# Attention of the layers in quarter tiles: 64x32 score tiles, probabilities turned by VectorE

### What does this kernel compute?

```
q, k, v = split(shift_tokens(x) @ Wqkv)          # 16 heads of 64
q, k = l2norm(q) * qs, l2norm(k) * ksc           # then the rotary turn of both
sim = q @ k.T * 8, in windows of 32 queries against 64 keys, masked
x = softmax(sim) @ v @ Wo + x
x = (a * gelu(gate)) @ W2 + b2 + x               # a, gate = layernorm(shift(x)) @ W1 + b1
```

### What was edited?

The layout of the attention and the order of the steps change; the other stages do not.

- Queries lie in `q_t` like the keys, without zeros. `heads_turn` and `heads_keep` make four whole copies of 128 partitions and 512 columns.
- `score` makes 64 products for an item, each with 64 rows (one head), 32 columns (one window of queries) and 64 moving columns, in two parts of 32. Odd and even heads go to two banks, so `mask_in` and the softmax have one bank each and no reuse within an item.
- `prob_turn` is one VectorE transpose in blocks of 32x32; the eight transposes of TensorE and both copies are gone.
- `attend` makes eight products of 32 rows by 512 columns, four quarters of the rows (the windows) and two key blocks that add up in PSUM. ScalarE makes all four copies.
- `halve` is new on GpSimd: it adds the two halves of each head's squares, and `norm2` sums 32 instead of 64.
- The banks are dealt out anew (the output of `attend` shares its banks with the scores and the turned heads) and `STEPS` is another order.

```diff
+    def halve(pool, g, n, u, side):
+        done(pool, g, "squared%d squared%d" % (2 * side, 2 * side + 1))
+        done(pool, g - 1, "sq_summed%d" % side)
+        whole = by_half(qk_sq[:, side * INNER:(side + 1) * INNER])
+        nc.gpsimd.tensor_tensor(half_of(side), whole[:, :, 0, :], whole[:, :, 1, :], ALU.add)...
...
-    scores = bank[4]
+    scores = (bank[2], bank[3])
...
+        done(act, g - 1, "shifted%d" % r)
+        done(act, g + SCORED_AT - ATTENDED_AT - 1, "y_kept%d" % r)
...
-        for hpp, w2, hpl in product(range(HP // 2), range(2), range(2)):
+        done(pe, g, "heads_kept%d heads_kept%d" % (2 * part, 2 * part + 1))
+        for hp, r, w in product(range(4 * part, 4 * part + 4), range(2), range(4)):
+            rows, first = slice(64 * r, 64 * r + 64), w * WIN
             ins = nc.tensor.matmul(
+                scores[r][first:first + WIN, hp * DH:(hp + 1) * DH],
+                q_t[rows, u, hp, first:first + WIN],
+                k_t[rows, u, hp, first:first + 2 * WIN], start=False, stop=True,
...
+    def prob_turn(dve, g, n, u):
+        done(dve, g, "probs")
+        done(dve, g - 1, "attended")
+        nc.vector.transpose(prob_t[:, :, :, :].rearrange("p k h q -> p h k q"),
+                            prob[:, u, :, :].rearrange("p r (h k j) -> p (r h) k j", k=2, j=WIN))...
...
+    y_banks = (bank[2], bank[3], bank[4], bank[5])
+    def attend(pe, g, n, u):
+        done(pe, g, "turned keys_kept")
+        done(pe, min(g + ATTENDED_AT - SCORED_AT, NITEM - 1), "shifted0 shifted1")
+        done(pe, min(g + ATTENDED_AT - TURNED_AT, NITEM - 1), "heads_kept2 heads_kept3")
+        for kb, w in product(range(2), range(4)):
+            rows = slice(w * WIN, (w + 1) * WIN)
+            ins = nc.tensor.matmul(y_banks[w][:, :], x_keys[rows, g % 3, kb, :],
+                                   prob_t[rows, kb, :, :].rearrange("p h q -> p (h q)"), start=(kb == 0), stop=(kb == 1))
...
+        "tensor": [(f_var, 8), (project, 4, 1), (attend, 7), (project, 4, 2), (project, 4, 3), (fill, 6, 6), (fill, 7, 4),
+                   (f_up, 8, "f_gates"), (heads_turn, 5, 0), (heads_turn, 5, 1), (out, 7, 0), (out, 7, 1), (f_up, 8,
+                   "f_values"), (out, 7, 2), (heads_turn, 5, 2), (heads_turn, 5, 3), (out, 7, 3), (f_down, 8), (score, 5, 0),
+                   (score, 5, 1), (f_centre, 7), (project, 3, 0), (keys_turn, 3)],
+        "scalar": [(square, 4, 1), (tables, 8, "gelu_and_others"), (keys_keep, 4, act_copy), (y_keep, 7, act_copy, 2), (y_keep,
+                   7, act_copy, 3), (y_keep, 7, act_copy, 1), (y_keep, 7, act_copy, 0), (square, 4, 2), (f_gelu, 8), (square, 4,
+                   3), (mask_in, 5, 1), (mask_in, 5, 0), (heads_keep, 5, act_copy, 0), (heads_keep, 5, act_copy, 1), (tables, 8,
+                   "natural_log_exp_and_others"), (heads_keep, 5, act_copy, 2), (heads_keep, 5, act_copy, 3), (norms, 4),
+                   (f_square, 7), (square, 3, 0), (f_std, 7), (exps, 5)],
+        "vector": [(f_hidden, 5), (norm2, 1, 0), (prob_turn, 3), (norm2, 1, 1), (residual, 4), (f_out, 5), (tops, 2, 0), (tops,
+                   2, 1), (shift, 2, 0), (shift, 2, 1), (cross, 0, 0), (cross, 0, 1), (f_norm, 4), (sums, 2), (cross, 0, 2),
                    (cross, 0, 3)],
+        "gpsimd": [(tail, 3), (halve, 1, 0), (probs, 3), (halve, 1, 1), (rope, 1, 0), (rope, 1, 1), (rotary_next, 2), (unit, 1,
+                   0), (unit, 1, 1)],
     }
-    DEEPEST = 5
+    DEEPEST = 8
```

More of the change, by code:

```diff
@@ L1698, in unit @@
                                 ALU.mult).then_inc(S["rotated%d" % side], 1)
-    def turn_bank(u, i):
-        return bank[2 + (u + i) % 2]
+    turn_banks = (bank[4], bank[5])
+    PARTS_TURNED = (0, 2, 1, 3)
     def keys_turn(pe, g, n, u):
         done(pe, g - NBLK, "xa_ready")
[L1709 to L1712, removed]
+        done(pe, g - 1, "keys_kept")
+        done(pe, g - KEYS_AHEAD - 1, "xb_ready")
+        for kb in range(2):
+            first = blk(n).start + (kb - 1) * WIN
+            ins = nc.tensor.transpose(bank[7][:, (1 + kb) * D:(2 + kb) * D], x_a[:, first:first + BLK], ident[:, :])
         ins.then_inc(S["keys_turned"], 1)
@@ L1728, in heads_turn @@
         else:
-            done(pe, g, "q_kept%d0 q_kept%d1" % (j - 2, j - 2))
+            done(pe, g, "heads_kept%d" % (i - 2))
         for m in range(4):
-            ins = nc.tensor.transpose(turn_bank(u, 1 + j)[:, m * P:(m + 1) * P],
+            ins = nc.tensor.transpose(turn_banks[i % 2][:, m * P:(m + 1) * P],
                                       qk_rot[:, u, (4 * j + m) * P:(4 * j + m + 1) * P], ident[:, :])
[L1733 to L1741, removed]
@@ L1788, in shift @@
[L1788 to L1797, removed]
+        ins.then_inc(S["scored%d" % part], 1)
@@ L1817, in probs @@
                           ALU.mult).then_inc(S["probs"], 1)
[L1822 to L1849, removed]
@@ L1980, in fill @@
         if g == NITEM - 1:
-            keep_busy(nc, pe, k.mask[:, 0, :], scores, times)
+            keep_busy(nc, pe, k.mask[:, 0, :], bank[0], times)
+    TURNED_AT, SCORED_AT, ATTENDED_AT = 2, 2, 3
+    KEYS_AHEAD = 3
     STEPS = {
-        "tensor": [(attend, 4, 0), (heads_turn, 2, 0), (f_up, 5, "f_gates"), (fill, 5, 4), (heads_turn, 2, 1), (attend, 4, 1),
-                   (f_up, 5, "f_values"), (fill, 5, 4), (score, 3, 1), (out, 4, 0), (f_down, 5), (fill, 5, 4), (out, 4, 1), (project, 0, 0),
-                   (project, 0, 1), (out, 4, 2), (heads_turn, 2, 2), (out, 4, 3), (heads_turn, 2, 3), (keys_turn, 1),
-                   (project, 0, 2), (f_centre, 4), (prob_turn, 3, 0), (project, 0, 3), (prob_turn, 3, 1), (f_var, 4), (fill, 4, 6),
-                   (score, 2, 0)],
@@ L1995, in layers_stage @@
-        "vector": [(f_norm, 5), (y_keep, 4, dve_copy, 0, 0), (shift, 3, 0), (norm2, 1, 1), (f_hidden, 5), (shift, 3, 1),
-                   (f_out, 5), (sums, 3), (cross, 0, 0), (cross, 0, 1), (residual, 4), (norm2, 0, 0), (cross, 0, 2),
+        "tensor": [(f_var, 8), (project, 4, 1), (attend, 7), (project, 4, 2), (project, 4, 3), (fill, 6, 6), (fill, 7, 4),
+                   (f_up, 8, "f_gates"), (heads_turn, 5, 0), (heads_turn, 5, 1), (out, 7, 0), (out, 7, 1), (f_up, 8,
+                   "f_values"), (out, 7, 2), (heads_turn, 5, 2), (heads_turn, 5, 3), (out, 7, 3), (f_down, 8), (score, 5, 0),
+                   (score, 5, 1), (f_centre, 7), (project, 3, 0), (keys_turn, 3)],
@@ L2012, in tensor @@
         pe.wait_ge(*k.mixed)
-        pe.wait_ge(S["layer_init"], 4)
+        pe.wait_ge(S["layer_init"], 3)
         pe.wait_ge(S["vo_kept"], VO_PARTS)
-        nc.tensor.matmul(scores[:, :], k.ident_bf[:, :], k.mask[:, 0, :], start=True, stop=True).then_inc(S["mask_room"], 1)
+        for room in scores:
+            ins = nc.tensor.matmul(room[:, :], k.ident_bf[:, :], k.mask[:, 0, :], start=True, stop=True)
+        ins.then_inc(S["mask_room"], 1)
         steps(pe, "tensor")
```

117 lines of the change are left out of this document (64 added, 53 removed).

### What does the profiler show before the change?

How to read it: one execution, slowest core, us unless ns; L and a number is a source line. 1 busy time by engine, 2 the same in 40 slices (tenths; PEclk the granted TensorE clock), 3 DMA queues, 4 the chain that set the end, 5 groups by cost and what they waited for, 6 DMA issues and landing times.

```text
span 790.0 us, 16636 instructions; the slowest of 8 cores (783.0 to 790.0 us)
## 1 busy us (share of the span) xinstructions
PE 737.2 (93%) x5941; PEld 537.4 (68%) x5946; DVE 588.8 (75%) x1025; ACT 621.6 (79%) x1190; POOL 445.5 (56%) x274
## 2 busy tenths in 40 slices
PE   8667999998887799999999999999999999999986
PEld 2334778777652477777777777777777777777864
DVE  3797332587649888888888888888888888888442
ACT  5675747786436589889899988998998899899873
POOL 2676011468657875666865576666656686655410
PEclk9998999999889999999999999999999999999999
DMA  6911200002720010003100130013000200000000
GB/s 180 311 63 39 68 1 2 0 2 78 215 88 0 2 55 1 2 16 82 47 2 2 57 87 2 2 55 89 2 1 2 82 2 1 2 1 2 2 1 18
DMA packets 13974, 32.86 MB, mean 42 GB/s; under 512 B 3340, under 2 KB 5932, under 8 KB 12356
## 3 DMA queue, kind: packets, MB, share of 16 engines
q1 hardware_dynamic: 13892, 31.79, 13.3%
HBM read 27.26 MB, written 4.52 MB: 40 GB/s over the span
## 4 chain that ended last, share of the span: by engine, by line
PE 75%; DVE 7%; issue 7%; POOL 4%; ACT 4%; DMA 1%; SPq 0%; DVEq 0%; POOLq 0%; ACTq 0%
PE banks L1869 13%; PE banks L1636 13%; PE banks L1781 7%; PE banks L1847 7%; PE banks L1731 6%; PE banks L1930 5%; PE banks L494 4%; PE banks L516 4%; DVE h L355 3%; PE banks L1832 3%; PE banks L1961 2%; POOL tap_acc L837 1%; PE banks L1453 1%; POOL qk_rot L1696 1%; POOL qk_rot L1689 1%
## 5 line engine op out<-in xcount | busy, mean ns | idle before, releaser
L1689 POOL TENSOR_TENSOR qk_rot<-qk_rot,rot_b 128x1024 f32<-128x1024 f32 x60 | 142.2, 2370 | 10.7 <-DVE rot_b L1683 10.7
L1816 POOL TENSOR_TENSOR prob<-prob,row_inv 128x1024 f32<-128x1024 f32 x30 | 57.1, 1905 | 159.6 <-DVE row_inv L1811 159.6
L1696 POOL TENSOR_TENSOR qk_rot<-qk_rot,rnorm 128x1024 f32<-128x1024 f32 x60 | 114.3, 1906 | 27.4 <-ACT rnorm L1660 27.4
L1869 PEld LDWEIGHTS banks<-y_t,w_vo 128*128 128x128 f32 x960 | 118.0, 191 | 16.0 <-issue 13.3
L1869 PE MATMUL banks<-y_t,w_vo 128*128 128x128 f32 x960 | 127.8, 277 | 0.7 <-ACT y_t L1606 0.5
L1636 PE MATMUL banks<-w_qk,x_a 128*128 128x512 f32 x240 | 122.0, 610 | 3.8 <-DVE rot_b L1683 3.5
L1682 DVE TENSOR_TENSOR qk_rot<-banks,rot 128x512 f32<-128x512 f32 x120 | 83.0, 691 | 24.6 <-ACT qk_sq L1642 24.4
L1642 ACT ACTIVATE qk_sq<-banks 128x512 f32<-128x512 f32 x120 | 71.7, 598 | 26.5 <-PE banks L1636 22.6
L1683 DVE TENSOR_TENSOR rot_b<-banks,rot 128x512 f32<-128x512 f32 x120 | 81.7, 681 | 0.0
L1935 ACT ACT_TABLE_LOAD x60 | 77.0, 1283 | 1.1
L1731 PE MATMUL banks<-ident,qk_rot 128*128 128x128 f32 x480 | 73.2, 276 | 2.7 <-issue 1.4
(11 more groups left out here) (194 smaller groups left out, 1445.7 us busy)
## 6 DMA issues: line engine op xcount, KB each, us to landing
w_qk<-in_w_qk SPq DMA_DIRECT2D x6, 1024.0 KB, 4.9
vo_mem<-vo_out SPq DMA_DIRECT2D x8, 512.0 KB, 5.4
w_vo<-vo_mem SPq DMA_DIRECT2D x4, 1024.0 KB, 4.9
wv_t<-in_wv_t SPq DMA_DIRECT2D x12, 256.0 KB, 3.7
w_o<-in_w_o SPq DMA_DIRECT2D x12, 256.0 KB, 4.9
w_up<-in_w_up SPq DMA_DIRECT2D x1, 2048.0 KB
w_dn<-in_w_dn SPq DMA_DIRECT2D x1, 2048.0 KB
w<-in_w SPq DMA_DIRECT2D x6, 341.0 KB, 3.0
```

Source lines behind the costliest of these rows:

```text
L1689: nc.gpsimd.tensor_tensor(both, both, rot_b[:, side * INNER:(side + 1) * INNER], ALU.add).then_inc(S["rope%d" % side], 1)
L1696: nc.gpsimd.tensor_tensor(heads, heads, rnorm[:, u, side * HEADS:(side + 1) * HEADS].unsqueeze(2).broadcast_to([P, HEADS, DH]), ALU.mult). ...
L1869: ins = nc.tensor.matmul(out_bank(u, 6)[:, 0:BLK], w_vo[:, layer % 2, HP * r + hp, :], y_t[:, i, :], start=(i == 0), stop=(i == HEADS - 1))
```

### How fast was the old version?

| | |
|---|---|
| median of 3 runs | 791.15 us (788.32 to 898.48) |
| span of the profiled execution, slowest core | 790.0 us (the eight cores 783.0 to 790.0) |
| granted clock, two dies | 0.990 and 0.988 |
| busy, share of the span | PE 93%, DVE 75%, ACT 79%, POOL 56% |
| chain that ended last | PE 75%, DVE 7%, issue 7%, POOL 4%, ACT 4% |

### Faster or slower?

The kernel now needs 4.2% less time.

The changed kernel takes 756.9 us (median of five runs), the one before 789.4 in the same session: a ratio of 0.958 (95% interval 0.956 to 0.961). The prediction was 760, with 744 to 802 as its range. The profiled span is 753.6 us on the slowest core, 745.9 on the fastest. In some runs one die or both have a lower granted clock and take longer (one of the five here, 844.1 us); ratios leave these out.

A forecast was written before the change was run, and what follows sets the result against it. PE filled the layer loop at 17.34 us per item; a 16.0 period through DVE and ACT saves 33.5 us over 25 periods, plus 2 for filling and draining and 1.15 from span to median: 760, range 744 to 802.

The forecast's parts named there:

- Scores: TensorE's score products per item: 1.3 us, near the lower end, with eight tiles running at once, against 2.16 before.
- bounds for two tiles at once: If only two TensorE tiles ran at once: score products 3.8 us and attend 3.9 us per item.
- first rival: TensorE score products cost by instruction number, 0.028 us each, so eight tiles gain nothing: 797 to 806 us; chance 0.15.
- second and third: At most two TensorE tiles run at once, 850 us, chance 0.07; VectorE's transpose takes 2.4 us, 790 us, chance 0.08.
- PE's other work: TensorE's work per item besides probability turns, score products and attend, with waiting taken out: about 11.4 us.
- The other engines: Work per item after the change: ACT 14.0, DVE 14.4, POOL 13.8 us; no busy time is the period, hand-overs are.
- The ring: Loop of waits setting the period: DVE's list, waiting 1.4 us for ACT's squares, closes at 16.0 us.
- It has 0.8 in hand, so scores up to 2.1 cost nothing: TensorE finishes its list at 15.2 us of the 16.0 period, so longer score products up to 2.1 us are free.
- What would show it: Signs in the changed kernel's chain: period 15.4 to 16.6, DVE and ACT appearing, PE busy near 0.92 of the loop.
- Cross waiting for the squares: Sign on DVE: cross's wait for ACT's squares grows from a few tenths to over a microsecond per item.
- Filling and draining: Start and end of the layer loop: 2 us more, from one more POOL step per dependent stretch, ends 0 and 5.
- The fourth rival: Hand-overs among DVE, ACT and PE cost 0.1 more each, or POOL's rotary copy delays turns: 779 to 786 us; chance 0.14.

### Why was the prediction right, and where it was not?

- *The time*: 760 against 756.9; the period 16.0 against 15.83 in the mean and 15.7 in the median. The span was to be 758.5 and is 753.6; part of that miss is hidden, as the median of the runs lies 3.3 above the span and not 1.15.
- *Scores* 1.3 against 1.45; *attend* 2.0 against 2.00; *transpose* 1.2 against 1.23. The bounds for two tiles at once (3.8 and 3.9) were far off. The first rival fell: 128 instructions went out in 1.29 us from first to last, 0.010 each, not 0.028. The second and third fell with the same rows.
- By the Trainium skill (TensorE: Matmul & The Clock Gate, section "Wait — 56ns, not 53.3ns?") start-to-start never drops below about 25 ns; the trace disagrees for neighbours on different tiles, which follow at 0.010 us on average, and agrees when the order puts four products in a row on one tile (4.38/128 = 0.034).
- *PE's other work*, "about 11.4": 15.68 less the 0.43 of idle time, attend and the scores is 11.8. The term was too small by 0.4. The waits that the rows named did go (out 0.89 for 1.12, values 0.67 for 0.86, turned heads 0.87 for 0.59 and 0.44); the half as much again that I read as spread over the other pieces was no waiting.
- *The other engines*: busy for 14.0 (DVE), 13.5 (ACT) and 13.7 (GpSimd) of an average period; forecast were 14.4, 14.0 and 13.8. No busy time is the period, as forecast, but PE's, 15.3, comes within 0.6 of it, where I had 14.7 and 1.3.
- *The ring*. The step that failed is "It has 0.8 in hand, so scores up to 2.1 cost nothing". The walk names no wait of attend, least of all the one for its banks: `done(pe, min(g + ATTENDED_AT - SCORED_AT, ...), "shifted0 shifted1")` holds attend until 3.0 us after DVE's start. With that and with the 11.8, PE's ring is 15.7, not 15.2. The list that I did walk, through DVE and ACT, came out too long (16.0 against 15.4). It holds up to the cross behind the output copies (8.4 in the walk, 541.74 - 533.32 = 8.42 in the trace); then the next cross waits for nothing (9.6 instead of 9.8), the steps behind it take 4.4 instead of 4.7, and the 0.2 that I added for hand-overs did not come. Two errors of about 0.5 in opposite directions left the number nearly right: that the period came out within 0.3 is luck, not the mechanism. The repeated transposes (0.43 paid for 0.44) show which ring is the real one. The second ring, DVE from `f_hidden` to `f_out` and PE from f_centre to the values, is 0.3 behind, as the two runs with more DVE work show; the walk did not have that one either.
- *What would show it*: in clean rounds the chain has DVE beside PE only between the scores and attend, and no ACT; and PE is busy for 0.97 of the loop where I had written 0.92. That sign was against my ring: PE still all but fills the loop, which the prediction itself names as what would make its mechanism wrong.
- *Cross waiting for the squares*: cross does wait over a microsecond, as forecast, 0.79 and 0.33 in the round shown and 0.79 and 0.47 in most others, but only the 0.47 is for a square alone. The 0.79 ends with PE's turned heads and the square together, the 0.33 just behind GpSimd's rotary table (533.27 + 2.90). The 0.79 costs nothing, as the run with the copy on VectorE shows.
- *Filling and draining* +2: filling took 3.2 more, the rest 0.2 less; the start of the layers came 2.2 earlier, on another core, which is luck. What lengthened the filling wasn't tried.
- *The fourth rival*, hand-overs adding up, did not come (by its own sum it is 777 to 785 us, not 779 to 786, and the first rival ends at 805, not 806); long rounds of another kind did, 0.15 a period or 4 us. Nothing in the prediction had instruction fetches in it.
- *The clock* stayed at 1.00 in the loop, as forecast.

### What carries over to other kernels?

Small matmuls cost by what their neighbours do: order them so that consecutive ones lie on different tiles, and read the pace from the start times, not from the mean duration (0.225 here in both kernels). When a change deals out PSUM banks anew, write down for each step which banks it writes and who must leave them, before walking the loop; that wait, not the data, closed the new ring. After a bottleneck goes, look for the second and third ring: here they were 0.3 us apart, both passed through two engines, and the same work was free in one place of an engine's list and paid in full in another.

### What did the runs show of the hardware that was not expected?

- A float32 product of 64 rows, 32 columns and 64 moving columns takes 0.020 us (two instructions of 0.010) when eight tiles alternate, 0.026 with four (1.66/64) and 0.07 (4.38/64) when four in a row share a tile.
- Four tiles of 32 rows stream 512 columns side by side at no loss: 16 instructions in 2.00 us, where 8 on two tiles of 64 rows took 2.12.
- In a stretch of 256 TensorE instructions in 1.5 us, instruction fetches of 16 KB went with gaps of 0.3 to 1.4 us in two to five of 30 items, and of up to 5.1 in another order behind a 1 MB load.
- VectorE's transpose in 32x32 blocks takes 1.23 us for 128x1024 float32, as much as a sum over the same elements (1.21).
